# An AdaLN, linear-scan and mixture-of-experts block: three turns of the expert loop written out instead of fifteen

## The chip, the core and the metric

The kernel runs on one core of a Trainium2 chip. Its time is the device time of one execution in microseconds (us). The span of a profiled execution runs from its first recorded instruction to its last. The engines are named as in the profile: PE is TensorE (matmuls; PEld are its weight loads), DVE is VectorE, ACT is ScalarE, POOL is GpSimd and SP is SyncE. An engine's name with a q behind it is its sequencer: the part that reads the instructions in order, does register arithmetic, waits on semaphores and takes branches.

## The reference

The input x has 32 sequences of 256 tokens, 128 features each: 8192 tokens. The block is cut here to what matters:

```python
x = x + ga * scan_gates(layernorm(x) * (1 + ca) + sa)      # gated linear scan along the sequence
h = layernorm(x) * (1 + cb) + sb
probs = softmax(h @ gate_w.T + gate_b)                     # 8 experts
topk_vals, topk_idx = top_k(probs, 2)
y = relu(h @ w1[e] + b1[e]) @ w2[e] + b2[e]                # 128 -> 512 -> 128, for each expert e
x = x + gb * sum over the token's two experts of topk_val * y
```

The modulations sa, ca, ga, sb, cb, gb come from one small matmul on a condition c. Everything is 32-bit floating point at the interface.

## The kernel before

The first stage, up to about 200 us of the trace, does the scan half of the block in 16 groups of 512 tokens, computes the gates, and scatters each token's row by indirect DMA into a DRAM tensor, sorted_rows, in which tokens with the same pair of experts lie together (28 pairs).

The second stage, the expert stage, is the one that the change touches. It works on tiles of 256 sorted tokens (TW = 256) that all have the same two experts. How many tiles there are depends on the data. It is computed on the chip and stands with each tile's first row and pair code in a small integer tile, table, from which each engine loads what it needs into registers. Tiles go in turns of two (BUFS = 2). MIN_TURNS is 16 and MAX_TURNS is 30. The number of turns that are run is the value turns, loaded from table.

For one tile the engines do this, each in its own instruction stream, tied together by semaphores:

- SP reads the tile's first row from table and starts two loads from sorted_rows (load_x, load_y; in the steady state reload_x and reload_y, each behind a wait).
- PE transposes the tile's inputs (turn, L1427: two transposes, the first PE work of a tile). ACT and DVE split them into a high and a low half-precision part (x_high L738, x_low L1219).
- PE does the first layer for two experts (layer1, L1441 to L1443: 24 matmuls of 256 columns). ACT applies bias and ReLU (hidden, L749). DVE splits the result (split, L1226 and L1228).
- PE does the second layer (layer2, L1453 for the bias and L1457 to L1460: 52 matmuls of 128 columns).
- ACT and DVE weigh the two experts, multiply by gb and add the residual (y_low L759, y_sum L1235 to L1247). POOL writes the 256 rows with two indirect DMAs (write_tile, L585).

PE is software-pipelined: a pass of its body transposes tile n + 1, does layer 1 of tile n and layer 2 of tile n - 1. Between the two layers it loads the next tile's pair code from table into a register (experts_of, L1431), and the weights' addresses are computed from it.

Each of the five engines has its turns twice in its code: first PEEL turns written out straight, in which the turn's number is a constant, and then a hardware loop (Fori) over the turns from PEEL up to the value turns, in which semaphore counts and table positions are computed from the loop's register. On PE it reads:

```python
for it in range(PEEL):
    for k in range(BUFS):
        turn(it, k + 1); layer1(it, k, now); nxt = experts_of(it, k + 1)
        ...
        before, now = now, nxt
hold(before, now)
with nc.Fori(PEEL, turns, engines=[pe.engine], hint_back_edge=True) as it:
    before, now = held_experts()
    for k in range(BUFS):
        turn(it, k + 1); layer1(it, k, now); nxt = experts_of(it, k + 1)
        layer2(it, k - 1, before)
        before, now = now, nxt
    hold(before, now)
```

Here hold (L1468) copies four expert registers, so that the next pass finds them, and L1490 is the Fori itself: branch, hint and loop arithmetic. The same pair of a straight and a looped form stands on ACT (L766 and L773), DVE (L1263 and L1271), POOL (L591 and L594) and SP (L449 and L458). After the loop there is the remainder of the last tile, and each engine drains (shown at L95).

Of the kernel before, what the change touches and what calls it, by code (L numbers as in the profile page):

```python
# [78 lines left out]
BUFS = 2  # L79
MIN_TURNS = TOK // TW // BUFS  # L80
MAX_TURNS = -(-(TOK // TW + PAIRS) // BUFS)
PEEL = MIN_TURNS - 1
EPS = 1e-5
ROOT = 0x5f3759df - (1 << 30) - (1 << 22)
NEG = -1e30
# [2 lines left out]
def adaln_moe_kernel(nc, x, Wg, bg, Wv, bv, Wd, bd, gate_w, gate_b, w1, b1, w2, b2, c, wmod, out):  # L88
# [6 lines left out]
    with ExitStack() as ctx:  # L95
# [274 lines left out]
        def loop_turns(eng):  # L370
            return eng.value_load(table[3:4, 0:1], min_val=MIN_TURNS, max_val=MAX_TURNS)
# [12 lines left out]
        def _(sp):  # L384
# [40 lines left out]
            def load_y(it, k):  # L425
                sp.dma_start(yin[k % BUFS][:, :, :], tile_rows(it, k)[:, :, D:ROW]).then_inc(y_tile_in[k % BUFS], 16)
# [6 lines left out]
            def reload_y(it, k):  # L433
                sp.wait_ge(yout_ready, it * BUFS + (k - BUFS + 1))
                sp.sem_inc(sp_turn, 1)
                load_y(it, k)
# [10 lines left out]
            for k in range(BUFS):  # L447
                load_y(0, k)
            for it in range(1, PEEL):  # L449
                if it == 2:  # L450
                    sp.wait_ge(landed, 2)
                for k in range(BUFS):
# [3 lines left out]
                    if it > 1:  # L456
                        reload_y(it, k - BUFS)
            with nc.Fori(PEEL, turns, engines=[sp.engine], hint_back_edge=True) as it:  # L458
                for k in range(BUFS):
# [16 lines left out]
        def _(pool):  # L476
# [104 lines left out]
            def write_tile(it, k):  # L581
                pool.wait_ge(yout_ready, it * BUFS + (k + 1))
                pool.sem_inc(pool_turn, 1)
                for t in range(HALVES):
                    pool.indirect_dma_start(out_rows, bass.IndirectOffsetOnAxis(midx[k][:, t:t + 1], 0),  # L585
                                            yout[k][:, t, :], None, bounds_check=TOK - 1, oob_is_err=False
                                            ).then_inc(written[k], 16)

            pool.wait_ge(table_ready, 1)
            turns = loop_turns(pool)  # L590
            for it in range(PEEL):  # L591
                for k in range(BUFS):
                    write_tile(it, k)
            with nc.Fori(PEEL, turns, engines=[pool.engine], hint_back_edge=True) as it:  # L594
                for k in range(BUFS):
# [4 lines left out]
        def _(act):  # L600
# [134 lines left out]
            def x_high(it, n):  # L735
                act.wait_ge(xT_ready, it * BUFS + (n + 1))
                after(act, hps_ready, it * (2 * BUFS) + (2 * n - 2))
                act.activation(xh[n % 2][:, :], bank[4 + n % 2][:, 0:TW], ACT.Copy).then_inc(xh_ready, 1)  # L738
# [14 lines left out]
            def y_low(it, n):  # L753
                k = n % BUFS
                act.wait_ge(y_tile_in[k], it * 16 + (n // BUFS * 16 + 16))
                act.wait_ge(yps_ready, it * BUFS + (n + 1))
                after(act, ymix_ready, it * BUFS + (n + 1 - BUFS))
                for t in range(HALVES):
                    ins = act.activation(ylo[k][:, t, :], bank[6 + t][:, 0:D], ACT.Copy,  # L759
                                         scale=yin[k][:, t, GATE0 - D:GATE0 - D + 1])  # L760
                ins.then_inc(ylo_ready, 1)
# [3 lines left out]
            x_high(0, 0)  # L765
            for it in range(PEEL):  # L766
                for k in range(BUFS):
# [3 lines left out]
                    if it * BUFS + k >= 1:  # L771
                        y_low(it, k - 1)
            with nc.Fori(PEEL, turns, engines=[act.engine], hint_back_edge=True) as it:  # L773
                for k in range(BUFS):
# [753 lines left out]
```

## Time and profile before

| what | us |
|---|---|
| median of 3 runs | 490.71 (490.58 to 492.09) |
| the profiled execution's own time | 493.06 |
| its span | 491.2 |
| first stage and sorting, to about | 200 |
| straight turns, tiles 4 to 30 (steady) | 219 to 374 |
| loop, turns 15 to 22 | 374 to about 470 |
| end of the last tile, write and drain | to 491.2 |

There are 92 indirect writes in the expert stage, two for each tile: 46 tiles, so 23 turns. Before the change 15 of them are straight and 8 are passes of the loop. The busy shares of the page are means over both stages, so the expert stage is read by itself.

### The profile page before, as it was taken

The numbers are of one execution on the slowest core, as the hardware profiler recorded it, in microseconds if no ns is written. First come the engines' busy times: TensorE is split into PE (matmuls) and PEld (weight loads), VectorE is DVE, ScalarE is ACT, GpSimd is POOL, SyncE is SP. The second block draws the span as 40 slices with busy tenths as digits, with TensorE's granted clock in tenths as the row PEclk, the third lists the DMA queues.
The fourth block names the chain that finished last, engine by engine and source line by source line (L and its number), as shares of the span: only waits on it lengthen the run. The fifth ranks groups of instructions, "written<-read, shape, count | busy, mean of one in ns | idle before, by whom it ended". The sixth has DMA issues, their size and how long they took to land.

```text
span 491.2 us, 15093 instructions
## 1 busy us (share of the span) xinstructions
PE 411.0 (84%) x4292; PEld 345.9 (70%) x4293; DVE 427.4 (87%) x1180; ACT 304.4 (62%) x758; POOL 213.1 (43%) x325
## 2 busy tenths in 40 slices
PE   1957888786976952699999999999999999999960
PEld 1533556463645741499999999999999899999950
DVE  4889899897848988899999999999999999999950
ACT  1436898785875530367776676777766666666620
POOL 7033340777776677413333333333333333333331
PEclk9989899898886555599999999999999999999985
DMA  8515534353221344523333333323333332222210
GB/s 231 164 53 174 169 108 141 136 199 129 82 98 67 136 158 156 157 57 88 89 89 92 107 94 93 83 73 84 81 81 101 87 83 74 76 77 77 71 40 0
DMA packets 48138, 51.03 MB, mean 104 GB/s; under 512 B 5455, under 2 KB 41760, under 8 KB 48083
## 3 DMA queue, kind: packets, MB, share of 16 engines
q1 hardware_dynamic: 39968, 33.17, 24.8%
q0 software_dynamic: 7040, 16.93, 9.4%
q8 instruction: 30, 0.49, 0.4%
q10 hardware_dynamic: 1074, 0.23, 0.2%
q14 instruction: 26, 0.20, 0.1%
HBM read 27.43 MB, written 24.70 MB: 106 GB/s over the span
## 4 chain that ended last, share of the span: by engine, by line
PE 59%; DVE 16%; POOL 11%; issue 7%; ACT 2%; DMA 2%; SPq 1%; POOLq 0%; ACTq 0%; DVEq 0%
PE bank L1457 8%; PE bank L1460 8%; PE bank L1458 8%; PE bank L1441 8%; PE bank L1443 8%; PE bank L1442 8%; POOL sorted_rows L561 7%; PE bank L1453 2%; PE bank L1427 2%; DVE xn L908 2%; DVE st L848 2%; PE bank L1314 2%; PE bank L1347 1%; DVE hs L922 1%; DMA xs<-in_L_attn_x_dram 1%
## 5 line engine op out<-in xcount | busy, mean ns | idle before, releaser
L585 POOL DMA_INDIRECT out_dram<-tg,midx x92 | 97.8, 1063 | 181.5 <-DVE tg L1247 167.5
L749 ACT ACTIVATE xs<-bank,b1col 128x256 f32<-128x256 f32 x368 | 139.4, 489 | 24.4 <-PE bank L1443 23.7
L1457 PE MATMUL bank<-w2hi,xs 128*128 x736 | 122.6, 220 | 0.0
L1458 PE MATMUL bank<-w2hi,w2f 128*128 x736 | 122.6, 220 | 0.0
L1228 DVE TENSOR_TENSOR w2f<-xs 128x1024 f16<-128x1024 f32 x92 | 112.8, 1226 | 3.2
L1460 PE MATMUL bank<-w2lo,xs 128*128 x736 | 101.9, 220 | 0.0
L1441 PE MATMUL bank<-xh,w1hi 128*128 128x256 f16 x368 | 101.6, 276 | 0.2 <-ACT xs L749 0.2
L1442 PE MATMUL bank<-xl,w1hi 128*128 128x256 f16 x368 | 101.5, 276 | 0.0
L1443 PE MATMUL bank<-xh,w1lo 128*128 128x256 f16 x368 | 101.5, 276 | 0.0
L561 POOL DMA_INDIRECT sorted_rows<-pay,idx x64 | 67.3, 1051 | 24.0 <-issue 19.5
L1458 PEld LDWEIGHTS bank<-w2hi,w2f 128*128 128x128 f16 x736 | 72.4, 98 | 0.0
L1457 PEld LDWEIGHTS bank<-w2hi,xs 128*128 128x128 f16 x736 | 72.2, 98 | 0.2
L1226 DVE CAST xs<-xs 128x1024 f16<-128x1024 f32 x92 | 64.3, 698 | 6.3 <-ACT xs L749 3.9
L759 ACT ACTIVATE xn<-bank,xs 128x128 f32<-128x128 f32 x92 | 28.7, 363 | 58.6 <-issue 29.4
L1314 PE MATMUL bank<-hT,wT 128*128 128x512 f32 x96 | 58.5, 728 | 2.6 <-ACT hT L629 2.6
L1460 PEld LDWEIGHTS bank<-w2lo,xs 128*128 128x128 f16 x736 | 57.1, 99 | 0.0
L1441 PEld LDWEIGHTS bank<-xh,w1hi 128*128 x368 | 36.5, 99 | 5.4 <-issue 0.7
L1443 PEld LDWEIGHTS bank<-xh,w1lo 128*128 x368 | 36.4, 99 | 4.6
L1442 PEld LDWEIGHTS bank<-xl,w1hi 128*128 x368 | 36.5, 99 | 4.5
L542 POOL TENSOR_TENSOR newton<-rstd 128x16 f32<-128x16 f32 (+2 forms) x27 | 8.4, 311 | 52.8 <-DVE rstd L877 51.3
L1239 DVE SCALAR_TENSOR_TENSOR hT<-bank,xs,xn 128x128 f32<-128x128 f32 x92 | 27.8, 344 | 3.8 <-ACT xn L759 3.8
L652 ACT ACTIVATE xn<-pay,nmr,rstd 128x128 f32<-128x128 f32 x64 | 26.4, 495 | 6.3 <-POOL nmr L552 6.3
(232 smaller groups left out, 701.4 us busy)
## 6 DMA issues: line engine op xcount, KB each, us to landing
xs<-sorted_rows SPq DMA_DIRECT2D x46, 260.0 KB, 2.8
xs<-sorted_rows SPq DMA_DIRECT2D x47, 128.0 KB, 2.7
sorted_rows<-padt SPq DMA_DIRECT2D x10, 582.0 KB, 5.2
w2f<-in_L_ffn_w_dram SPq DMA_DIRECT2D x4, 512.0 KB, 3.8
xs<-in_L_ffn_w_dram SPq DMA_DIRECT2D x4, 512.0 KB, 4.0
xs<-in_L_attn_x_dram SPq DMA_DIRECT2D x3, 512.0 KB, 9.4
out_dram<-tg,midx POOLq DMA_INDIRECT x92, 3.0
sorted_rows<-pay,idx POOLq DMA_INDIRECT x64, 2.7
```

The costliest lines, as they stand in the source:

```text
L561: pool.indirect_dma_start(sorted_rows, bass.IndirectOffsetOnAxis(idx[:, t:t + 1], 0), pay[:, slot(g) * GT + j, :], None).then_inc(scattere ...
L585: pool.indirect_dma_start(out_rows, bass.IndirectOffsetOnAxis(midx[k][:, t:t + 1], 0), yout[k][:, t, :], None, bounds_check=TOK - 1, oob_i ...
L749: ins = act.activation(hf[e][:, cc, :], bank[2 * e + cc // 2][:, (cc % 2) * TW:(cc % 2 + 1) * TW], ACT.Relu, bias=b1col[:, bass.ds(ex[e] * ...
L1226: dve.tensor_copy(hh[n % 2][e][:, :, :], hf[e][:, :, :]).then_inc(hh_ready, 1)
L1228: dve.tensor_tensor(hl[n % 2][e][:, :, :], hf[e][:, :, :], hh[n % 2][e][:, :, :], ALU.subtract).then_inc(hl_ready, 1)
L1314: pe.matmul(bank[1 + i][:, :], wT[:, i, :], hT[g % 2][:, :], start=True, stop=True).then_inc(z_ready, 1)
L1441: pe.matmul(o, whi, xh[n % 2][:, :], start=True, stop=False)
L1442: pe.matmul(o, whi, xl[n % 2][:, :], start=False, stop=False)
L1443: ins = pe.matmul(o, wlo, xh[n % 2][:, :], start=False, stop=True)
L1457: pe.matmul(o[t], hh[n % 2][e][:, cc, t * P:(t + 1) * P], whi, start=False, stop=False)
L1458: pe.matmul(o[t], hl[n % 2][e][:, cc, t * P:(t + 1) * P], whi, start=False, stop=False)
L1460: ins = pe.matmul(o[t], hh[n % 2][e][:, cc, t * P:(t + 1) * P], wlo, start=False, stop=(cc == HC - 1))
```

## The change

PEEL, the number of turns that every engine has written out straight, goes from 15 to 3. Turns 0 to 2 (six tiles) are straight, turns 3 to 22 are passes of the loop. The loop's body, the arithmetic on the tiles, the buffers, the semaphores and the number of turns are the same.

```diff
@@ -79,7 +79,7 @@
 BUFS = 2
 MIN_TURNS = TOK // TW // BUFS
 MAX_TURNS = -(-(TOK // TW + PAIRS) // BUFS)
-PEEL = MIN_TURNS - 1
+PEEL = 3
 EPS = 1e-5
 ROOT = 0x5f3759df - (1 << 30) - (1 << 22)
 NEG = -1e30
```

## Rows read from the trace of the kernel before

**Rows 1.** The page: PE's busy time, and the last chain by engine.

```profile
PE 411.0 (84%) x4292; PEld 345.9 (70%) x4293; DVE 427.4 (87%) x1180; ACT 304.4 (62%) x758; POOL 213.1 (43%) x325
...
PE 59%; DVE 16%; POOL 11%; issue 7%; ACT 2%; DMA 2%; SPq 1%; POOLq 0%; ACTq 0%; DVEq 0%
```

**Rows 2.** Windows: length, busy us (count) PE, PEld, DVE, ACT, POOL, clock, DMA.

```profile
219.00:374.00 155.00, 155.00 (x2107) 147.36 (x2105) 149.45 (x271) 108.92 (x297) 55.24 (x55) 1.00 0.34 88
374.00:464.00 90.00, 88.75 (x1178) 81.25 (x1176) 84.40 (x152) 60.49 (x166) 34.48 (x31) 1.00 0.31 82
```

**Rows 3.** Chain that ended last, from 180 us: start, length, what.

```profile
219.06 0.22 PE bank L1427 x2
...
374.22 0.22 PE bank L1427 x2
...
386.02 0.38 PE bank L1427 x2
386.40 0.23 PE bank L1441
389.14 0.17 issue
...
398.15 0.22 PE bank L1427 x2
...
457.66 0.22 PE bank L1427 x2
```

**Rows 4.** Groups by line, layer 2's first weight loads: 219 to 374, then 386 to 464.

```profile
L1453 PEld LDWEIGHTS bank<-b2row,ones 128*128 128x128 f16 x108 | 9.4, 98 | 0.6
...
L1453 PEld LDWEIGHTS bank<-b2row,ones 128*128 128x128 f16 x52 | 4.0, 98 | 3.2 <-issue 3.1
```

**Rows 5.** PE's sequencer by line, ns min/median/max: L1490, L1468, then L1431 (219 to 374).

```profile
L1490 PEldq BRANCH_PREFETCH_HINT  x8: 31/31/55, 373.5 to 457.1; - x8
L1490 PEldq FUSED_REGOPS  x8: 155/155/168, 373.6 to 457.2; - x8
L1490 PEldq COMPARE_BRANCH  x8: 83/227/281, 385.3 to 468.7; - x8
...
L1468 PEldq FUSED_REGOPS  x9: 212/238/240, 373.1 to 468.4; - x9
...
L1431 PEldq TENSOR_LOAD <-table x27: 297/302/312, 220.3 to 369.7; - x27
```

**Rows 6.** The other engines' loop branches by line: POOL, DVE, ACT, SP.

```profile
L594 POOLq COMPARE_BRANCH  x8: 44/49/75, 396.4 to 479.9; - x8
...
L1271 DVEq COMPARE_BRANCH  x8: 55/61/84, 388.6 to 472.1; - x8
...
L773 ACTq COMPARE_BRANCH  x8: 44/49/73, 386.2 to 469.8; - x8
...
L458 SPq COMPARE_BRANCH  x8: 55/55/73, 372.8 to 456.0; - x8
```

**Rows 7.** Waits between 386 and 464: us in total, times, longest.

```profile
POOL out_dram L585 <- DVE tg L1247: 44.2, 13, 3.4
```

**Rows 8.** DMA queues (packets, MB, share): 219 to 374, then 386 to 464.

```profile
q8 instruction: 21, 0.34, 1.0%
q14 instruction: 13, 0.11, 0.2%
...
q1 hardware_dynamic: 7118, 5.20, 26.4%
q0 software_dynamic: 854, 1.00, 3.8%
```

**Rows 9.** The page's DMA issues: KB of each, median us from issue to landing.

```profile
xs<-sorted_rows SPq DMA_DIRECT2D x46, 260.0 KB, 2.8
```

**Rows 10.** The end: drain by line, and SP's waits over the whole span.

```profile
L95 POOLq DRAIN  x1: 11043/11043/11043, 480.0 to 480.0; - x1
...
SPq L472 <- DMA out_dram<-tg,midx: 15.0, 2, 9.0
```

## The prediction

> **What bounds the kernel now.** I began with the page. PE is busy 84% of the span and the last chain is mostly PE's, with POOL, DVE and issue time from the first stage and the very end [rows 1]. Those shares mix two stages, so I then cut the expert stage into windows. In the straight part, 219 to 374 us, PE is busy 155.00 of 155.00 us at a granted clock of 1.00, the higher of its two levels (2.4 GHz). In the part that is the loop, 374 to 464 us, the clock is 1.00 too, but PE is busy 88.75 of 90.00 us [rows 2]. The reader should see that PE sets the pace in both parts and that the kernel before already holds the thing we need: eight passes of the very loop whose pass count goes up. What is to be priced is a difference between two rates that stand side by side in one trace.
>
> For the rates I read the chain in order of time and took one event per tile, the two transposes at L1427. In the straight part they go from 219.06 to 374.22 us in 27 tiles [rows 3]: 155.16 / 27 = 5.747 us for a tile, 11.493 us for a turn of two. In the loop a pass begins with the transposes of tile 2 it + 1. Turn 15 starts at 374.22, turn 16 at 386.02, turn 17 at 398.15, turn 22 at 457.66 [rows 3]. So turn 15 takes 11.80 us, turn 16 takes 12.13 us, and turns 17 to 21 take (457.66 - 398.15) / 5 = 11.902 us each. Against the straight turn that is +0.31, +0.64 and then a steady +0.409 us.
>
> Then I asked where the 0.41 us comes from. PE does the same matmuls in both forms. The groups by line show it: the first weight loads of layer 2, L1453, have 0.6 us of idle time ahead of them in 155 us of straight code, and 3.2 us in 78 us of loop, nearly all put down to issue, that is, to no other engine [rows 4]. In the chain the pass that starts at 386.02 first loses time at its first layer 1 matmul (0.23 us long, where its neighbours step by 0.11) and then has an issue piece at 389.14, ahead of layer 2 [rows 3]. The sequencer's own rows give the reason. At each back edge PE's sequencer does hold (238 ns), compare and branch (227 ns), the hint (31 ns) and the loop's arithmetic (155 ns) [rows 5]: 0.65 us in which it hands PE no matmul. In straight code it also stops once for each tile, for the load from table (302 ns) [rows 5], and PE loses nothing: the sequencer is far enough ahead of PE to cover that. In the loop the back edge eats that lead, the next load from table finds it used up, and PE runs dry before layer 2. The lead recovers in the second half of the pass, so the loss is paid once for each pass and does not grow.
>
> **The change, part by part.**
>
> *Removed: twelve straight turns on each engine (turns 3 to 14).* They cost 12 x 11.493 = 137.9 us on PE.
>
> *Added: the same twelve turns as passes of the loop.* The first two passes are dearer (+0.31 and +0.64), but there are a first and a second pass before as well as after. They move from turns 15 and 16 to turns 3 and 4 and cancel. What is added is twelve steady passes: 12 x 0.409 = 4.9 us. I bound the price of a pass from both sides by the two irregular passes: all twelve like the cheap first one gives 12 x 0.31 = 3.7 us, all twelve like the dear second one 12 x 0.64 = 7.7 us. I take 0.409, because five passes in a row agree on it and the added ones are of that kind.
>
> *The other engines' branches.* ACT, DVE, POOL and SP add twelve back edges each, with branches of 49, 61, 49 and 55 ns [rows 6]. I cost these at nothing, and the cover is PE. DVE is the tightest: 149.45 us of work in 155 us of straight code [rows 2], 5.54 us for each 5.747 us tile, so 11.1 us for a turn. A loop pass gives it 11.9. With the branch, and the rest of its back edge bounded by PE's whole 0.65 us, it needs at most 11.8. If that cover were gone DVE would pace the loop, and each of 20 passes would cost the excess. POOL waits for DVE 44.2 us in the 78 us between 386 and 464 [rows 7], so POOL has room.
>
> *Instruction traffic.* In the straight part 21 and 13 instruction packets arrive (0.34 and 0.11 MB). From 386 to 464 us there are none: only the two data queues have rows [rows 8]. The change therefore takes away most of that traffic from 240 us on. I cost the gain at nothing, because PE has no idle time in the straight part that it could give back [rows 2]. The gain is bounded by nothing at the low end and, at the high end, by the 0.6 us of rows 4.
>
> Against this change speaks a rule of the Trainium skill (Runtime: NRT & Kernel Launch, Instruction fetch mechanics): a taken branch whose target is no longer in the sequencer's two-page window has to fetch the target's page before it can go on. By that rule every added pass could pay a fetch, and the sum would be larger than mine; the trace of before shows six back edges in a row with no instruction packet at all, so here the loop's code was held.
>
> The Trainium skill (Advanced Engine Details and Errata, Control Flow Timing) also states about 108 ns for a compare-and-branch. By that figure alone the sum would be an estimated 12 x 0.108 = 1.3 us. PE's row has 227 ns for it, and the rate of the passes, which holds all that hangs on the branch, has 0.409 us.
>
> *The ends.* The first stage, the start of the expert stage (turns 0 to 2 stay straight), and the last pass with its drain are the same code. The last turns are loop passes in both kernels.
>
> **The sum.** The profiled span was 491.2 us, its execution 493.06 us (1.9 us lie around the span), and the median of the runs 490.71, 2.35 us below the profiled time. 491.2 + 4.9 = 496.1 us of span, 498.0 us for a profiled execution, and 490.71 + 4.9 = 495.6 us for a run. That is 1.0% slower. A change under 0.3% (1.5 us) can't be told from none here.
>
> **The rivals.**
>
> *A. The loop's code does not stay put.* The loop of PE now lies elsewhere in its code, and how it falls on the blocks that are fetched may differ. If each pass had to wait for a fetch, the nearest rows for its price are the dearest pass, +0.64 [rows 3], and, for a whole transfer waited for from issue to landing, 2.8 us [rows 9]. Twenty passes cost 12.8 to 56 us, of which the loop of before already pays about 3.4 (0.31 + 0.64 + 5 x 0.409 + 0.4 in turn 22): +9.4 to +53 us, 500 to 543 us. For it: the second pass costs 0.64, so something is not yet in place there. Against it: no instruction packet between 386 and 464 [rows 8]. Chance 0.05.
>
> *B. Another engine falls behind in a long loop.* Eight passes may hide a lag that twenty would show. DVE has at least 0.1 us left in a pass by the bound above. If it lacked 0.2 us instead, the twelve added passes would cost 0.6 each, and the sum would be 7.2 us: 498 us. Against it: L1453 waits for issue and not for DVE through 464 us [rows 4]. Chance 0.04.
>
> *C. The cost is a matter of phase, and mostly hidden.* If the sequencer came into the loop at turn 3 with more lead, the back edge would stay covered and only part of it would show. At the branch's 227 ns less its cover, say 0.1 us for a pass, it is 1.2 us: 492, no change that can be told. Against it: the five steady passes agree to 0.01 us, so the loop finds its own phase, whatever it started with. Chance 0.05. The Trainium skill's figure for a compare-and-branch (Advanced Engine Details and Errata, Control Flow Timing), taken as the whole price of a pass, would also end here, at an estimated 492.0 us.
>
> *D. The end gets shorter, and the kernel is not slower.* One mechanism: POOL's last drain takes 11.04 us from 480.0 us on, and everything waits for it. SP has seen the last write land at about 483 us (the last of its two waits at L472), so some 8 us of the drain come after all the data is out [rows 10]. If that were a backlog from writes that come 5.75 us apart, a longer stretch at 5.95 us might leave less of it. It decides from 3.4 us less (then within 0.3%) and makes the kernel faster from 6.4 us less; the most is 8 us, 487.6 us. Against it: POOL idles over half of its time before its writes [rows 7], the number of writes is the same, and the last turns are loop passes already. Chance 0.04, half of it faster.
>
> **How the numbers follow.** My forecast, twelve steady passes, gets 0.82; with A and B slower by over 0.3% has 0.91. C and half of D give 0.07 for no change, the other half of D 0.02 for faster. The forecast's own range is 494.4 (3.7 us) to 498.4 (7.7 us); the lower part is the likelier, since 0.41 is seen five times and 0.64 once. I set 494.0 to 498.0 us: the lower bound with 0.4 us for the spread between runs, and at the top B and all but the dearest passes. Left out are A, C, D and the tail of the forecast.
>
> **What would show it.** If I am right, the transposes step by 5.75 us through tile 6, passes from turn 5 on take 11.90 us to the end, PE's clock stays at 1.00, L1453's idle time by issue grows about two and a half times (20 passes for 8), and the sequencer's rows at L1490 stand 20 times with the same medians. The instruction queues fall silent from about 250 us on. If packets appear in the loop, it is A. If L1453 or L1441 wait for DVE or ACT, it is B. Passes near 11.6 us would be C, and a drain at L95 well under 11 us D. The forecast is wrong above all if the price of a pass depends on where in the code the loop lies, which one trace can't show.

## The result, and the profile after

The changed kernel is slower. Its median is 498.34 us (10 runs, 494.48 to 500.88), against 490.77 us for the kernel before on the same chip (10 runs). The ratio is 1.0138, with a 95% interval of 1.0098 to 1.0178: 0.0138 x 490.77 = 6.8 us, or 7.6 us between the two medians. The forecast was +4.9 us and 495.6 us. The direction came out as forecast, but the median lies 0.3 us above the top of the range of 494.0 to 498.0 us. By the ratio the changed kernel comes to 1.0138 x 490.71 = 497.5 us, just inside it. The room at the top had been left for rival B and for dearer passes, so it is luck that the result comes this close to the range. A term was missed.

The profiled execution of the changed kernel took 501.97 us and counts as a slow one, so only stretches between the same events are compared below, not whole spans.

To find the term, I cut both profiled executions at the same three events: the first transposes (L1427) of tile 3, those of tile 46 (the last that are made; tiles count from 0, so it lies one past the 46 real ones), and the end. These are the windows of the kernel before. The columns are start:end, length, the busy time and count of PE, PEld, DVE, ACT and POOL, PE's granted clock, DMA share and GB/s.

```profile
0.00:213.15 213.15, 151.25 (x808) 102.29 (x810) 178.66 (x730) 125.72 (x270) 115.26 (x233) 0.82 0.41 137
213.15:463.64 250.49, 249.24 (x3357) 233.84 (x3355) 238.85 (x430) 173.43 (x473) 91.29 (x86) 1.00 0.32 85
463.64:491.20 27.56, 10.54 (x133) 9.79 (x130) 9.92 (x22) 5.28 (x15) 6.52 (x7) 0.73 0.08 23
```

The same three windows of the kernel after:

```profile
0.00:213.84 213.84, 156.47 (x808) 104.73 (x810) 178.85 (x729) 125.92 (x270) 115.33 (x233) 0.78 0.41 136
213.84:469.51 255.67, 251.78 (x3358) 232.23 (x3355) 240.25 (x431) 173.45 (x473) 96.08 (x86) 1.00 0.31 82
469.51:500.00 30.49, 11.07 (x133) 10.16 (x130) 9.94 (x22) 5.28 (x15) 6.51 (x7) 0.71 0.08 22
```

The reader is to see that the middle window, where the twelve turns were exchanged, grew by 5.18 us (forecast 4.9). The last window, costed at nothing, grew by 2.9 us. The first window holds code that the change does not touch. Over the fourteen profiles taken of all kernels here, its end lies anywhere from 210 to 214.6 us, so its 0.7 us is not put down to the change.

The chain that ended last shows both terms (start, length, what). Before the loop the tiles step by (231.25 - 214.01) / 3 = 5.747 us. The first pass begins at 237.00, and from turn 5 (260.81) to turn 22 (463.50) there are 17 passes: (463.50 - 260.81) / 17 = 11.923 us each. In [rows 3] a steady pass took 11.902 us. So a pass costs 0.43 us more than a straight turn, and twelve cost 5.2 us.

```profile
214.01 0.23 PE bank L1427 x2
...
231.25 0.22 PE bank L1427 x2
237.00 0.22 PE bank L1427 x2
...
260.81 0.23 PE bank L1427 x2
...
463.50 0.22 PE bank L1427 x2
469.67 0.22 PE bank L1427 x2
...
477.82 0.28 PE bank L1453 x2
...
478.86 2.27 issue
481.13 0.29 PE bank L1458
```

The last two lines are the missed term. In the last tile's layer 2, behind the loop, PE stands still for 2.27 us and waits for no other engine. The view of the waits gives the same 2.3 us to issue (line, who it waited for, us in total, times, longest):

```profile
PE bank L1458 <- issue: 2.3, 1, 2.3
```

In the rows of PE's sequencer nothing happens from 478.33 to 481.15 us. The DMA queues (packets, MB, share) show what arrives. From 237 to 478 us only the two data queues have rows, with no instruction packet in twenty passes. From 478 to 494 us there are instruction packets again, and the first of q8, 16 KB, moves at 478.45, just as the sequencer stops.

```profile
q1 hardware_dynamic: 21620, 15.89, 26.1%
q0 software_dynamic: 2624, 3.71, 4.5%
...
q0 software_dynamic: 128, 0.11, 2.5%
q8 instruction: 2, 0.03, 1.0%
```

In the kernel before, a q8 packet moves inside the loop's first pass, between 374 and 386 us. No such gap follows the loop there. A further packet moves at 470.1 us, and the sequencer does not stop for it.

```profile
q8 instruction: 1, 0.02, 0.5%
```

So the first reading was: PE's next block of code is fetched only when it is reached, behind the loop, and PE waits for it. That is a mechanism read from rows and had still to be tested.

The rows of the loop's own instructions (ns min/median/max) are those of [rows 5], 20 times for 8:

```profile
L1490 PEldq BRANCH_PREFETCH_HINT  x20: 31/31/55, 236.2 to 462.9; - x20
L1490 PEldq FUSED_REGOPS  x20: 155/155/168, 236.3 to 463.0; - x20
L1490 PEldq COMPARE_BRANCH  x20: 83/232/281, 248.0 to 474.6; - x20
```

And the drain of [rows 10] is shorter by the row, but not in what it costs:

```profile
L95 POOLq DRAIN  x1: 10151/10151/10151, 489.7 to 489.7; - x1
```

From the end of the last indirect write to the end of the span there are 9.47 us, against 9.46 before. In all fourteen profiles it is 9.46 or 9.47. The row is shorter only because the drain begins at another point ahead of that write.

### The profile page after: what moved, and what is told of

It reads as the page before. It is cut to its first block, busy times and chain, and to the rows that moved or that the text cites. A ratio compares the mean times of both kernels' runs of the same rounds, so it can differ in the third digit from the quotient of the medians.

```text
span 500.1 us, 15729 instructions
## 1 busy us (share of the span) xinstructions
PE 419.3 (84%) x4292; PEld 347.1 (69%) x4293; DVE 429.0 (86%) x1180; ACT 304.7 (61%) x758; POOL 217.9 (44%) x325
## 4 chain that ended last, share of the span: by engine, by line
PE 63%; DVE 13%; POOL 9%; issue 8%; SPq 2%; ACT 2%; DMA 2%; POOLq 0%; ACTq 0%; DVEq 0%
PE bank L1458 8%; PE bank L1457 8%; PE bank L1460 8%; PE bank L1441 8%; PE bank L1443 8%; PE bank L1442 8%; POOL sorted_rows L561 6%; PE bank L1314 4%; PE bank L1453 3%; PE bank L1427 2%; PE bank L1347 2%; PE bank L1320 1%; DVE st L848 1%; DMA xs<-in_L_attn_x_dram 1%; DVE hs L922 1%
## 5 line engine op out<-in xcount | busy, mean ns | idle before, releaser
L585 POOL DMA_INDIRECT out_dram<-tg,midx x92 | 102.6, 1115 | 184.0 <-DVE tg L1247 170.0
L1460 PE MATMUL bank<-w2lo,xs 128*128 x736 | 102.0, 221 | 0.0
L1443 PE MATMUL bank<-xh,w1lo 128*128 128x256 f16 x368 | 100.9, 274 | 0.0
L1314 PE MATMUL bank<-hT,wT 128*128 128x512 f32 x96 | 62.8, 777 | 1.9 <-ACT hT L629 1.9
L1460 PEld LDWEIGHTS bank<-w2lo,xs 128*128 128x128 f16 x736 | 57.2, 99 | 0.0
L1443 PEld LDWEIGHTS bank<-xh,w1lo 128*128 x368 | 36.3, 99 | 4.5
L1314 PEld LDWEIGHTS bank<-hT,wT 128*128 128x128 f32 x96 | 20.0, 237 | 17.2 <-issue 13.5
```

The source lines that it names most:

```text
L1314: pe.matmul(bank[1 + i][:, :], wT[:, i, :], hT[g % 2][:, :], start=True, stop=True).then_inc(z_ready, 1)
L1443: ins = pe.matmul(o, wlo, xh[n % 2][:, :], start=False, stop=True)
L1460: ins = pe.matmul(o[t], hh[n % 2][e][:, cc, t * P:(t + 1) * P], wlo, start=False, stop=(cc == HC - 1))
```

## The experiments

Two things were to be tested. Theory 1: a pass costs 0.4 us because the back edge uses up the sequencer's lead (how far it is ahead of PE), so that the load from table can't be covered. Its rivals are a fetch per pass (A), or a cost of the branch in itself. Theory 2: the gap behind the loop is one fetch of PE's code, and where it falls depends on where the loop lies in PE's blocks. Its rivals are a chance event in one execution, or a wait for another engine. All ratios stand against the kernel before, run on the same chip alongside.

**The same kernel again.** No edit.

> The changed kernel once more, unaltered. In its first profile the loop cost what was forecast (11.92 us a pass), and 3 us more were lost behind the loop: PE's sequencer stood from 478.33 to 481.15 us in the last layer 2 while an instruction packet came in at 478.45. Theory: that fetch comes with where the code lies and so is in every run; then this profile has an instruction packet on q8 behind the loop and a gap of 2 to 3 us ahead of an L1458 there, and the time is 495.3 + 2.8 = about 498 us. Rival: the gap was a chance of that one execution; then the gap is absent here, and the time is near 495.5 us.

Measured: 498.66 us, ratio 1.0127 [1.0047, 1.0207]. The chain has the gap in the same place, a little longer:

```profile
478.94 2.54 issue
```

The 255.67 us between tile 3 and tile 46 came out equal to the digit. The gap belongs to the kernel, not to one execution.

**The loop's head put elsewhere in PE's blocks.** Kernels with an edit in one line, where the argument places the loop's first instruction at a given place within a block:

```diff
-            with nc.Fori(PEEL, turns, engines=[pe.engine], hint_back_edge=True) as it:
+            with nc.Fori(PEEL, turns, engines=[pe.engine], hint_back_edge=True, head_slot={pe.engine: 103}) as it:
```

> Three straight turns, but PE's loop is set to begin at slot 103 of a fetch block of 256 instructions, where it lay in the kernel before by the count of PE's instructions between its instruction packets (401 in a pass, so the pass ends at slot 504 of the two blocks and the block boundary falls just behind the loop instead of in the middle of the last layer 2). Fetch theory: the gap behind the loop goes, the passes stay at 11.9 us, time about 495.5 us. Rival (gap by chance, or by the smaller code as such): no change against the unaltered kernel.

Measured: 498.55 us, 1.0177 [1.0086, 1.0269]. The passes stayed at 11.92 us. The gap did not vanish. It moved to the front of the last layer 2 and shrank. The chain:

```profile
475.06 1.10 issue
476.16 0.27 PE bank L1453 x2
```

The sequencer's stop is 0.92 us long and lies some 8 to 11 instructions behind the loop, with a q8 packet at 473.8. The place moved with the loop's head, as theory 2 says. I had expected no gap at all, so only part of the expectation held.

With 136 in place of 103, the loop of 401 instructions lies on three blocks of 256 instead of two:

> Three straight turns, PE's loop at slot 136: a pass now lies on three fetch blocks (136 to 537). If the sequencer holds only two blocks, each back edge waits for a fetch, instruction packets come in every pass, and 20 passes lose about 1 to 3 us each: 515 to 555 us. If it holds three or more, the passes stay at 11.9 us, and the code behind the loop is already in, so the gap at the end is gone: about 495.5 us.

Measured: 496.57 us, 1.0125 [1.005, 1.0201]. There is no gap. The last layer 2 begins in the chain like this:

```profile
252.72 0.22 PE bank L1427 x2
...
466.84 0.22 PE bank L1427 x2
...
474.60 0.23 issue
474.83 0.28 PE bank L1453 x2
```

There are 18 passes between the first two rows, so a pass takes (466.84 - 252.72) / 18 = 11.896 us, the price in the kernel before (11.902). The times of the runs do not tell this kernel from the two with a gap, as their intervals overlap. What the gap costs is read from the profiles. From 245 to 472 us the queues are only these:

```profile
q1 hardware_dynamic: 20451, 15.02, 25.0%
q0 software_dynamic: 2432, 3.34, 4.5%
```

A loop on three blocks pays no fetch in any of those passes. Rival A of the prediction is refuted in the form that it had (a fetch each pass). The Trainium skill (Runtime: NRT & Kernel Launch, Instruction fetch mechanics) says that a taken branch to a page outside a two-page window must fetch it first. This loop on three blocks is the case where that would show, and the trace disagrees with it for PE: no packet in the passes, and no dearer pass. In the changed kernel the one fetch that PE waited for came behind the loop's exit, where the branch is no longer taken.

The other way round, the kernel before with its loop's head at 31, so that the block behind the loop is not yet there at the exit:

> The kernel before (fifteen straight turns) with PE's loop set to slot 31, where it lies in the changed kernel by the same count. Fetch theory: the passes stay at 11.9 us and the gap of 2 to 3 us appears in the last layer 2: about 493.3 us against 490.7. Rival (the gap belongs to the long loop or the short straight part): no gap, 490.7 us.

Measured: 491.9 us, 1.0013 [0.9971, 1.0056], no difference. The sequencer did stop, for 1.72 us, some 80 instructions behind the loop, with a q8 packet at 470.5. But it fell where PE had its queue full of matmuls and the granted clock had fallen, so that they lasted 0.11 us each in the chain instead of 0.06, and PE never stood still. The stop came where it was forecast and its price did not. A stop of the sequencer costs time only as far as it is longer than the lead.

**The load from table put elsewhere.** If the lead is what matters, it should help to load where the lead is largest. Two kernels, both with the head at 136. The first moves the load of the pass's first half behind its layer 2:

```diff
                     layer1(it, k, now)
-                    nxt = experts_of(it, k + 1)
+                    if k == 1:
+                        nxt = experts_of(it, k + 1)
                     layer2(it, k - 1, before)
+                    if k == 0:
+                        nxt = experts_of(it, k + 1)
                     before, now = now, nxt
```

> Three straight turns, PE's loop at slot 136 as in the run before (11.90 us a pass, +0.40), and one instruction group moved: in the first half of a pass the load of the next pair code from table stands behind layer 2 and no longer between the layers. It is the same number of instructions. Theory of the lead: the back edge (0.65 us without a matmul) uses up what the sequencer is ahead, and the load (0.30 us and what hangs on it) finds nothing left; with half a pass between them PE's idle time ahead of L1453 goes and a pass takes 11.5 to 11.7 us, 4 to 8 us less over 20 passes. Rival: the branch itself costs PE a fixed 0.4 us; then a pass still takes 11.9 us.

Measured: 500.34 us, 1.0169 [1.0094, 1.0244], and the passes became dearer:

```profile
248.72 0.33 PE bank L1427 x2
...
467.06 0.30 PE bank L1427 x2
```

(467.06 - 248.72) / 18 = 12.13 us. The second does both loads in the middle of the pass, behind the first layer 2:

```diff
-                    nxt = experts_of(it, k + 1)
                     layer2(it, k - 1, before)
-                    before, now = now, nxt
+                    if k == 0:
+                        later = [experts_of(it, 1), experts_of(it, 2)]
+                    before, now = now, later[k]
```

> As the run with the load moved, but both loads of a pass stand together in its middle, behind the first layer 2, so that none stands between two layers. Theory of the lead: the second load no longer weakens the lead ahead of the back edge, so a pass is as short as with one load moved or shorter, 11.5 to 11.65 us, unless two loads in a row (about 1.2 us) outrun the lead by themselves, in which case the loss shows at L1427 or L1441 in the middle of the pass. Rival of a fixed price: 11.9 us.

Measured: 504.39 us, 1.0256 [1.0181, 1.033]. (471.80 - 249.06) / 18 = 12.37 us a pass, with an issue piece in the middle of each pass, ahead of the transposes:

```profile
249.06 0.23 PE bank L1427 x2
...
254.95 0.46 issue
255.41 0.44 PE bank L1427 x2
...
471.80 0.23 PE bank L1427 x2
```

Both are worse, and my picture of the lead, that it recovers with time between two stops, was too simple. So I measured it: for every group of matmuls, the time from the sequencer's register instruction ahead of it (L1443, L1460) to the matmul on PE. This is worked out from single records of the trace of before; it is no row of a view. In us:

```
                                  end of    behind the   end of
                                  layer 1   table load   layer 2
straight tile (298 to 304)         1.556      0.742       0.983
loop pass, first half              0.743      0.208       0.787   (0.203 at its start, behind the back edge)
loop pass, second half             1.186      0.418       0.983   (0.759 at its start)
```

In layer 2 the lead never passes 0.985 us. There it stands at a ceiling, as if a queue were full (0.985 / 0.056 us, the matmul's step in the chain, is 17.6 matmuls). In layer 1 the matmuls last twice as long (0.11 us), and the same queue is worth over 1.5 us. By this reading the place behind layer 1, where the kernel has its load, is the best, and behind layer 2 the worst, since the lead there is capped whatever came before. The traces of the two kernels, worked out in the same way, agree. In the first (the pass at 407 us) the lead is 0.984 us at the end of the first layer 2 and 0.205 us behind the load that was moved there, and the second half's load finds 0.632 us and leaves 0.209. So the pass runs out of lead twice. In the second (the pass at 410 us) the two loads together take it from 0.983 to 0.162 us. In the loop's first half the lead stands at 0.203 us behind the back edge, and the table load then finds 0.743 us where straight code has 1.556 us.

**More, and nothing else, at the back edge.** Theory 1 says that there is no cover left in a pass, so that every further instruction at the back edge costs its full time. Head at 136, and four waits on a semaphore that has long been reached, at the end of the body (in the code that runs they are two waits, and a register addition that is no longer merged with its neighbour: three instructions more):

```diff
                 hold(before, now)
+                for _ in range(4):
+                    pe.wait_ge(table_ready, 1)
```

> Three straight turns, loop at slot 136, and ahead of the back edge PE's sequencer takes three more waits on a semaphore that has long been reached: no work for PE, only some 0.1 us each for its sequencer, estimated from the steps between register instructions in the trace. Theory of the lead: the lead is used up already, so the sequencer's added time shows in full: +0.3 us a pass, 12.2 us. Rival of a fixed price for the branch: the added time lies under PE's queue as the waits in straight code do, and a pass stays at 11.9 us.

Measured: 500.5 us, 1.0195 [1.0131, 1.026].

```profile
251.84 0.23 PE bank L1427 x2
...
471.45 0.22 PE bank L1427 x2
```

(471.45 - 251.84) / 18 = 12.20 us: 0.30 us more than in the kernel with the head at 136, for three instructions. In the sequencer's rows the three take 0.31 us (427.52 to 427.82), so nothing of it is hidden. It is lost right behind the back edge: in a pass at 416 us the transposes last 0.43 us in the chain and the first matmul behind them 0.25, where the pass at 398.15 of the kernel before has 0.22 and 0.15.

The counter-test in straight code: the kernel before with three more such instructions in each straight tile, ahead of the table load, and the loop unchanged.

```diff
                     layer1(it, k, now)
+                    for _ in range(6):
+                        pe.wait_ge(table_ready, 1)
                     nxt = experts_of(it, k + 1)
```

> The kernel before with three waits on a semaphore long reached ahead of the load from table in each tile of the straight turns; the loop is as it was. The sequencer's lead at that point is 1.5 us in straight code, and 0.74 us after the load, by the steps between register instructions and the matmuls behind them. Theory of the lead: 0.3 us more for the sequencer stays covered, and a straight tile takes 5.75 us as before, where the same kind of addition cost 0.3 us a pass in the loop. Rival (PE pays for every sequencer instruction between matmuls): 6.05 us a tile.

Measured: 490.8 us, 0.9992 [0.9956, 1.0029].

```profile
211.38 0.22 PE bank L1427 x2
...
372.29 0.22 PE bank L1427 x2
```

These are 28 tiles: (372.29 - 211.38) / 28 = 5.747 us, as in [rows 3]. The lead behind the table load, 0.70 to 0.74 us in the kernel before, is 0.40 to 0.59 us here, and PE lost nothing. Three short sequencer instructions (two waits and an addition there, three waits here) cost 0.30 us at the back edge and nothing in straight code, so the back edge has no lead to spare.

Where a pass of the kernel before loses its time speaks against the last rival, a cost of the branch in itself. The chain of the pass at 398.15 us:

```profile
401.03 0.20 issue
401.23 0.28 PE bank L1453 x2
```

In straight code there is no issue piece here, and L1453's two matmuls step by 0.11 us. So 0.20 + 0.17 = 0.37 us of the 0.41 are lost behind the load from table, and 0.04 us at the first matmul behind the back edge (0.15 for 0.11). Together these show theory 1.

**The loop without its hint.** PE's loop alone, without the hint for the back edge that its sequencer takes at the head of each pass:

```diff
-            with nc.Fori(PEEL, turns, engines=[pe.engine], hint_back_edge=True) as it:
+            with nc.Fori(PEEL, turns, engines=[pe.engine]) as it:
```

> The changed kernel with PE's loop built without the prefetch hint for its back edge. If the hint is what keeps the block behind the loop from being fetched, then without it that block comes in within the first passes and the gap of 2.5 us in the last layer 2 goes; whether the back edge then has to fetch its own head shows in instruction packets: none and 11.9 us if the blocks are all held, or one or more a pass and 1 to 3 us a pass more. If the hint is without effect here, the profile is as that of the unaltered changed kernel.

Measured: 493.67 us (10 runs), 1.0058 [1.002, 1.0095], less than half of the change's loss.

```profile
258.45 0.22 PE bank L1427 x2
...
458.77 0.22 PE bank L1427 x2
```

(458.77 - 258.45) / 17 = 11.784 us: a pass is cheaper by 0.14 us than with the hint. And the gap is gone. The q8 packet with the block behind the loop comes at 241.5 us, in the first pass, and PE's clock stays high in the last layer 2:

```profile
472.70:475.70 3.00, 2.90 (x51) 2.86 (x52) 0.89 (x3) 0.00 (x0) 1.06 (x2) 1.00 0.02 5
```

From tile 46 to the last matmul it takes 11.06 us, against 15.43 us in the changed kernel.

Could the kernel before gain from this? Once with PE's hint left out, and once with those of all five engines:

> The kernel before (fifteen straight turns) with PE's loop built without the prefetch hint. In the three-turn kernel that took a pass from 11.92 to 11.78 us and let the block behind the loop come in early. If the hint costs the same here: 8 passes x 0.12 = 1 us less in the loop, and at most 1.4 us less in the last tile, so 488.5 to 490 us against 490.8. Rival: without the hint the back edge has to fetch where the loop lies here; then instruction packets appear in each pass and the passes are over 12 us.

Measured: 490.71 us (12 runs) against 490.6 us (29 runs), 1.0004 [0.9975, 1.0033]. The passes do shrink, (458.51 - 411.35) / 4 = 11.79 us, but eight passes save about 0.9 us, below what the runs resolve.

> As the run before this one, but without the hint on all five engines. The other four engines are not what sets the pace, so the same time as with PE's hint alone taken out, within 0.3%; only their code behind the loop could come in earlier or later, which would show as a step of DVE, ACT or SP after the last pass.

Measured: 490.37 us (12 runs), 0.9977 [0.9949, 1.0004], passes of 11.79 us. The interval holds no change. No version here is shown to beat the kernel before.

**Half of the change.** Nine straight turns: six more passes than before, and another place of the loop.

```diff
-PEEL = MIN_TURNS - 1
+PEEL = 9
```

> Nine straight turns, all else as it was: 14 passes in place of 8 or 20. The price per pass is linear: 6 more passes x 0.41 = 2.5 us more than the kernel before from tile 3 to tile 46, half of what three straight turns cost there. Behind the loop: from where the gap lay with three straight turns, six more turns of 390 instructions (36 slots more within a block) put the block's end only a few instructions behind the loop, as at slot 103, so the last layer 2 should start about 0.9 us late and have no gap inside. Rival: the gap inside the last layer 2 goes with fewer straight turns, so half of it or all of it is here.

Measured: 495.79 us, 1.01 [1.0053, 1.0147].

```profile
326.58 0.22 PE bank L1427 x2
...
457.74 0.22 PE bank L1427 x2
...
471.68 3.58 issue
```

The price of a pass is confirmed: (457.74 - 326.58) / 11 = 11.924 us, and from tile 3 to tile 46 it takes 253.08 us, 2.59 us more than before (six passes by 0.43 are 2.6). The gap behind the loop is not what I expected. It should have been like that of the kernel with the head at 103, about 0.9 us. The sequencer stopped for 3.40 us about 6 instructions behind the loop, and the q8 packet moved only at 472.8 us. In the kernel with the head at 103 the packet came earlier against the stop. Why a fetch starts ahead of the stop in one kernel and not in another stays open.

## Why the prediction was right or wrong, by its steps

**PE paces both parts, and a pass costs 0.409 us.** Right. PE's clock is 1.00 over all twenty passes, the steady pass takes 11.92 us (forecast 11.90), and the straight tiles keep their 5.75 us. Twelve passes came to 5.2 us where 4.9 was forecast. Changing the number of straight turns to nine gave six times the same price.

**The back edge eats the lead and the table load finds none.** Right in its cause: instructions added at the back edge cost all of their 0.30 us, and added in straight code cost nothing. In its detail it was too simple. The prediction said that the lead recovers in the second half of the pass. It does, to 0.983 us, but that is a ceiling in layer 2 and not a matter of time. So the two kernels that moved the load became slower, against what I had expected of both.

The groups of L1453 (busy us, mean ns, idle time ahead of them) show the loss in the same place as in [rows 4], 386 to 464 us:

```profile
L1453 PEld LDWEIGHTS bank<-b2row,ones 128*128 128x128 f16 x52 | 4.0, 98 | 3.0 <-issue 2.8
```

**Other engines, instruction traffic.** Right. L1453 still waits for issue, not for DVE (rival B refuted). The page has 12 q8 packets where the kernel before has 30, and the time gained by that is nothing that can be seen.

```profile
q8 instruction: 12, 0.20, 0.2%
```

**"The ends. The first stage, the start of the expert stage (...), and the last pass with its drain are the same code."** Wrong, and this is the step that failed. The code is the same, but not where it lies in PE's blocks, and the loop's exit is where that matters. From tile 46 to the last matmul it took 15.43 us for 12.47, +2.96 us. This is rival A's mechanism, which I had priced per pass, acting once at the exit. The nearest price that I had for it, 2.8 us for a transfer waited for from issue to landing [rows 9], is what the sequencer's stop lasted (478.33 to 481.15, 2.8 us), of which the chain shows 2.27 us as PE's. That the two figures agree is luck, as in three other kernels the stop lasted 0.92 to 3.40 us. The rest of the 2.96 us is 0.17 us more of issue ahead of L1453 (0.40 for 0.23) and some 0.5 us of slower matmuls: without the gap the stretch shown at the end of this section takes 7.50 - 2.27 = 5.23 us for 4.70, at a lower granted clock. 5.2 + 3.0 = 8.2 us is what the profiles give, and the runs' interval of 4.8 to 8.7 us (0.0098 and 0.0178 of 490.77) holds it.

A count of instructions fits the place. A block of PE is 16 KB (0.49 MB / 30 packets in the kernel before), the body has 401 instructions and the code behind it 130. With the head put at 103 or 31, the loop begins in one block and ends in the next, so the block after that begins 512 - 401 - 103 = 8 or 512 - 401 - 31 = 80 instructions behind the loop. That is where the sequencer stopped (8 to 11, and about 80). The 256 instructions to a block that this takes are those that the Trainium skill states (Advanced Engine Details and Errata, ISA Cache), and the places agree. In the changed kernel the stop is some 46 behind, which puts its head at about 65. My own count before these runs had put it at 31, so I could not have said from the code alone where the gap would fall.

The same working answers why the kernel before had no gap. Its twelve further straight turns of 390 instructions are 4680, 72 more than eighteen blocks, so its loop begins at about 65 + 72 = 137, not at the 103 that I had counted. It therefore lay on three blocks, like the loop with its head at 136. The loop itself needed the third block, which holds the code behind it too, and a packet moved in the first pass, between 374 and 386 us. So the change took the loop from three blocks to two and left the code behind it in a block that no pass had needed. By this count the head at 103 was not the place of the kernel before, which is why it did not bring back that kernel's exit. This was worked out from the count afterwards and is not tested by a run of its own.

The prediction had warned that the price of a pass might depend on where the loop lies. That held only a little for the passes (11.90 us on three blocks, 11.92 on two), and for the exit it decided.

**Rivals C and D.** Both refuted: the steady passes were no cheaper than forecast, and what follows the last write is 9.46 or 9.47 us in every profile.

**What else in the last tile varies.** PE's granted clock falls in the last layer 2 in some kernels and not in others. Over that stretch it is 0.58 in the changed kernel (gap included), 0.64 in the kernel before, and 1.00 with the head at 136. The changed kernel's windows row:

```profile
477.80:485.30 7.50, 5.16 (x52) 4.70 (x52) 0.67 (x3) 0.01 (x1) 1.96 (x2) 0.58 0.07 19
```

The kernel before:

```profile
471.80:476.50 4.70, 4.62 (x52) 4.33 (x52) 0.80 (x3) 0.04 (x1) 1.95 (x2) 0.64 0.07 24
```

With the head at 136:

```profile
474.80:478.00 3.20, 3.15 (x52) 2.91 (x52) 0.83 (x3) 0.00 (x0) 1.31 (x2) 1.00 0.04 11
```

The same 52 matmuls take 1.5 us more at the mixed clock. What tells the two cases apart was not found.

## What to carry to other kernels

A loop on an engine that paces the kernel costs what its sequencer can't hide: look at how far the sequencer is ahead at the back edge and at each load into a register, and leave such stops behind long instructions, not behind short ones. Cost the exit of a loop apart from its passes: code behind it that is the same can lie in a block that is not there yet, and the number of turns written straight, or the place of the head, decides that. When a change moves code, "the same code" is no reason to cost a stretch at nothing.

## What the runs showed of the hardware that I had not expected

- The hint for PE's back edge has a row of 31 ns, but costs 0.14 us a pass (11.92 against 11.784 us). With it, the changed kernel had the block behind the loop brought only at the exit; without it, in the first pass.
- A loop of PE on three blocks of 256 instructions ran 18 passes with no instruction packet at all.
- The sequencer's lead over PE has a ceiling of 0.985 us in layer 2's matmuls (0.056 us each), and passes 1.5 us in layer 1's (0.11 us each).
- A fetch of one block at a loop's exit stopped the sequencer for 0.92, 1.72, 2.8 and 3.40 us in four kernels. In the chain PE lost from nothing to some 3.3 us by it (3.58 us of issue, where 0.23 us stand without a fetch), as its queue covered it or not. From the q8 packet to the sequencer's next instruction it took 2.3 to 2.7 us each time. What differed was how early the packet came: 1.4 us ahead of the stop with the head at 103, 1.0 us behind its start with nine straight turns.
